# Output projection from float16 parts, a filled lead stage and a reordered list for GpSimd in a two-sublayer transformer block

### What does this kernel compute?

```python
q, k, v = x @ Wq, x @ Wk, x @ Wv            # x is the normalised input
k, v = repeat each of 4 kv heads 4 times
q, k = rope(q), rope(k)
scores = einsum('bhqd,bhkd->bhqk', q, k) / sqrt(256)
o = einsum('bhqk,bhkd->bhqd', softmax(scores), v)
attn = o.reshape(B, S, D) @ Wo

x = x + layernorm(attn(layernorm(x)))
x = x + layernorm(einsum('bsd,od->bso', layernorm(x), ternary(Wf) * alpha) + bias)
```

### Which lines change?

Four things change together.

1. In the lead stage each unit is followed by three float32 128x128 matmuls in place of one float16; in its first two steps four matmuls that sum the squares of the columns of Wo and Wv stand there instead.
2. The output projection reads float16 high and low parts of the attention output and of Wo, three products of parts for each of two row tiles: six float16 matmuls a tile where there were two float32. GpSimd makes the parts of the attention output, a copy and a subtraction for each pair of heads. Powers of two from the sums of squares scale Wo and V, and ScalarE's copy of the projection scales back. The epilogue of the very last half stays in float32.
3. The epilogue stands one step later in every half, not in one half alone.
4. The moments of the input for a coming batch row go from the second half of a batch row (8 of them at steps 5 to 10) to the first half of the next (steps 16 to 31), and its normalisation from step 18 to step 3 of the half after. V, K and Q jobs, rotations, loads and stores have other steps.

```diff
@@ -81,9 +81,9 @@
 PRO_EARLY = {13: [("XT", 0, 0), ("XT", 1, 0)], 14: [("XT", 0, 1), ("XT", 1, 1)], 19: [("K",)],
              21: [("Q", 0, 0)], 24: [("Q", 0, 1)]}
 PRO = {2: [("XT", 0, 0)], 3: [("XT", 1, 0)], 4: [("XT", 0, 1)], 5: [("XT", 1, 1)],
-       15: [("Q", 0, 0)], 16: [("K",)], 30: [("Q", 0, 1)]}
-
-PRO1 = {5: [("VT",)], 7: [("VN",)], 16: [("Q", 1, 0)], 30: [("Q", 1, 1)]}
+       16: [("Q", 0, 0)], 17: [("K",)], 31: [("Q", 0, 1)]}
+
+PRO1 = {2: [("VT",)], 4: [("VN",)], 17: [("Q", 1, 0)], 31: [("Q", 1, 1)]}
 PRO1_ALONE = {21: [("V", 0), ("V", 1)], 22: [("V", 2), ("V", 3)], 23: [("WT",)],
               25: [("Q", 1, 0)], 26: [("Q", 1, 1)]}
@@ -94,23 +94,24 @@
              25: [("FF", 0, 1)], 26: [("FF", 1, 1)], 27: [("FF", 2, 1)], 28: [("FF", 3, 1)]}
-X_MOM_FIRST, X_MOM = (0, 1, 2, 3, 4, 5, 6, 7), (5, 5, 5, 5, 8, 8, 9, 10)
+X_MOM_FIRST, X_MOM_SECOND, X_MOM = (0, 1, 2, 3, 4, 5, 6, 7), (2, 2, 2, 2, 4, 9, 9, 10), (16, 17, 21, 23, 26, 26, 31, 31)
 A_MOM, Y_MOM, F_MOM = (9, 10, 11, 11), (15, 15, 16, 16), (27, 27, 30, 30)
-INVERT, SPREAD, SCALED = {22: 0, 4: -1}, {22: 0, 4: -1}, {27: 0, 7: -1}
-
-X_NORM_FIRST, X_NORM, A_NORM, Y_NORM, F_NORM = 8, 18, 12, 17, 31
+INVERT, SPREAD, SCALED = {22: 0, 4: -1}, {22: 0, 4: -1}, {25: 0, 7: -1}
+
+X_NORM_FIRST, X_NORM_SECOND, X_NORM, A_NORM, Y_NORM, F_NORM = 8, 18, 3, 12, 17, 31
 ACT_SPLIT, BIAS = {21: 0, 23: 1}, {26: (0, 1), 28: (2, 3)}
-X_LOAD_FIRST, X_LOAD, STORE, RES_LOAD = 15, 6, 3, 10
-K_ROT, Q_ROT_FIRST, Q_ROT = 28, 22, 8
-K_SWAP = 22
-K_STAGE = 31
+X_LOAD_FIRST, X_LOAD, STORE, RES_LOAD = 15, 8, 6, 11
+K_ROT, Q_ROT_FIRST, Q_ROT = 20, 22, 8
+K_SWAP = 19
+K_STAGE = 24
 Q_STAGE, Q_LOAD, Q_LOAD_FIRST = 14, 16, 6
 V_TAKEN = {19: (0, 1), 27: (2,)}
 XT_TILES = 2
 KEY_ROWS, QUERY_ROWS = 24, 29
-ROOM = {"Q": 2, "K": 2, "VT": 3, "WO": 1, "FF": 1}
+NORM_OUT, ROOT_OUT, SCALE_OUT, PART_OUT = 3 - LEAD, 6 - LEAD, -3, -2
+ROOM = {"Q": 2, "K": 2, "VT": 3, "WO": 1, "FF": 1, "HT": 1}
 XT_JOBS = ((0, 0), (1, 0), (0, 1), (1, 1))
 X_SPLIT_FIRST, X_SPLIT = {15: (0, 1, 2, 3)}, {3: (0,), 4: (1,), 5: (2,), 6: (3,)}
 ALL = (0, 2)
@@ -142,7 +143,7 @@
     def __init__(self, b, qc, scores=True, maxima=STEPS, turned=range(1, HKV + 1), pro=None, pro1=None,
-                 epi=None, late=None, rot=None, base=0, first=0, steps=STEPS, load_x=None, mom=None, flush=True):
+                 epi=None, late=None, rot=None, base=0, first=0, steps=STEPS, load_x=None, mom=None, normed=None, flush=True):
         self.b, self.qc = b, qc
         self.scores = scores
         self.maxima = maxima
@@ -157,16 +158,19 @@
         self.rot = rot
         self.load_x = load_x
         self.mom = mom
-        self.early = pro is not None and mom is not None
-        self.x_mom = X_MOM_FIRST if self.early else X_MOM
-        self.x_norm = X_NORM_FIRST if self.early else X_NORM
+        self.normed = normed
+        self.early = pro is not None and mom == pro
+        second = mom is not None and mom == normed and not self.early
+        self.x_mom = X_MOM_FIRST if self.early else X_MOM_SECOND if second else X_MOM
+        self.x_norm = X_NORM_FIRST if self.early else X_NORM_SECOND if second else X_NORM
         self.x_load = X_LOAD_FIRST if self.early else X_LOAD
         self.x_split = X_SPLIT_FIRST if self.early else X_SPLIT
         self.flush = flush
         self.alone = not scores and not maxima
         self.very_first = scores and not flush
-        self.behind = 1 if scores and epi is not None and pro is None and pro1 is None else 0
+        self.behind = 1 if scores and epi is not None else 0
         self.last = self.alone and epi is not None
+        self.lead = not scores and not self.alone
         self.group0 = b * NGROUP + qc * HKV
         self.pair0 = b * (NGROUP // 2) + qc * (HKV // 2)
         self.place = {}
...
@@ -387,7 +407,7 @@
         def schedule(half, eng, prepare=None):
-            h = Half(0, 0, scores=False, maxima=0, turned=(), pro=0, pro1=0, mom=0, flush=False)
+            h = Half(0, 0, scores=False, maxima=0, turned=(), pro=0, pro1=0, mom=0, normed=0, flush=False)
             half(h)
             at = h.count
             if prepare:
@@ -397,16 +417,17 @@
                      load_x=1, pro1=0, flush=False)
             half(h)
             at += h.count
-            h = Half(0, 0, pro=1, mom=1, load_x=2, base=at, flush=False)
+            h = Half(0, 0, pro=1, mom=1, normed=1, load_x=2, base=at, flush=False)
             half(h)
             at += h.count
             for b in range(B - 2):
                 h = Half(b, 1, pro1=b + 1, epi=(b, 0), late=(b - 1, 1) if b > 0 else None, rot=(b + 1, 0),
-                         base=at, mom=b + 2)
+                         base=at, mom=2 if b == 0 else None, normed=b + 2)
                 half(h)
                 at += h.count
                 h = Half(b + 1, 0, pro=b + 2, epi=(b, 1), late=(b, 0), rot=(b + 1, 1),
-                         base=at, load_x=b + 3 if b + 3 < B else None)
+                         base=at, load_x=b + 3 if b + 3 < B else None,
+                         mom=b + 3 if b + 3 < B else None)
                 half(h)
                 at += h.count
             h = Half(B - 2, 1, pro1=LAST, epi=(B - 2, 0), late=(B - 3, 1), rot=(LAST, 0), base=at)
@@ -594,11 +615,17 @@
                 eng.wait_ge(ring_full, h.done("WO", ST - 1, 1))
             eng.tensor_tensor(attnT[:, pair % DT, :], pairs[:, pair % DT, :], inv_rows[:, pair % DT, :], ALU.mult)\
                .then_inc(divided, 1)
+            nth = h.pair0 + pair + 1
+            hi, lo = (attn_parts[:, m, pair % DT, :] for m in range(2))
+            eng.wait_ge(divided, nth)
+            eng.tensor_copy(hi, attnT[:, pair % DT, :]).then_inc(attn_high, 1)
+            eng.wait_ge(attn_high, nth)
+            eng.tensor_tensor(lo, attnT[:, pair % DT, :], hi, ALU.subtract).then_inc(attn_parted, 1)
         def roots(eng, h, s):
-            if h.mom is not None and s == h.x_norm:
-                join(eng, st_x, KT, x_mom, h.mom)
+            if h.normed is not None and s == h.x_norm:
+                join(eng, st_x, KT, x_mom, h.normed)
                 root(eng, st_x, KT, x_norm)
             if h.epi is not None:
                 nth = h.epi[0] * 2 + h.epi[1]
@@ -616,8 +643,8 @@
             if s in SCALED and (h.scores if SCALED[s] >= 0 else h.flush and not h.last):
                 scale_heads(eng, h, SCALED[s])
-            if h.mom is not None and s == h.x_norm:
-                normalise(eng, x_in, x_in, st_x, KT, x_norm, h.mom, KT + 1)
+            if h.normed is not None and s == h.x_norm:
+                normalise(eng, x_in, x_in, st_x, KT, x_norm, h.normed, KT + 1)
             if h.pro is not None:
                 if s in h.x_split:
                     for n in h.x_split[s]:
@@ -855,14 +882,48 @@
                 eng.tensor_copy(pick_rows, ident[:, :].rearrange("p (c j r) -> p c j r", c=ST, j=G)[:, :, :, 0:1]
                                 .broadcast_to([P, ST, G, HD])).then_inc(pick_made, 1)
+            def square_out():
+
+                eng.wait_ge(late_loaded, 4 * 16)
+                eng.wait_ge(proj_loaded, 3 * 16)
+                eng.tensor_tensor(attnT[:, :, 0:D], wo_sb[:, :, :], wo_sb[:, :, :], ALU.mult).then_inc(out_squared, 1)
+                eng.tensor_tensor(actT[:, :, 0:HKV * HD], wv_sb[:, :, :], wv_sb[:, :, :], ALU.mult).then_inc(out_squared, 1)
+
+            def root_out():
+
+                eng.wait_ge(out_normed, 2)
+                eng.tensor_scalar(out_norms[:, :], out_norms[:, :], NORM_LEAST, None, ALU.max).then_inc(out_rooted, 1)
+                eng.wait_ge(out_rooted, 1)
+                eng.tensor_tensor(out_units[:, :], out_norms[:, :], m_half[:, 0:2], ALU.pow).then_inc(out_rooted, 1)
+                eng.wait_ge(out_rooted, 2)
+                eng.tensor_scalar(out_units[:, :], out_units[:, :], ENTRY_MOST, None, ALU.mult).then_inc(out_rooted, 1)
+
+            def part_out():
+
+                eng.tensor_scalar(wo_sb[:, :, :], wo_sb[:, :, :], out_scales[:, 0:1], None, ALU.mult).then_inc(wo_scaled, 1)
+                eng.wait_ge(wo_scaled, 1)
+                eng.tensor_copy(wo_parts[:, 0, :, :], wo_sb[:, :, :]).then_inc(wo_high, 1)
+                eng.wait_ge(wo_high, 1)
+                eng.tensor_tensor(wo_parts[:, 1, :, :], wo_sb[:, :, :], wo_parts[:, 0, :, :], ALU.subtract)\
+                   .then_inc(wo_parted, 1)
+
             def take_v(h, b, g):
-                eng.tensor_copy(v_cols[:, g, :, :].rearrange("p k (c v) -> p k c v", v=2)[:, :, :, 0], v_next[:, :, g * HD:(g + 1) * HD])\
-                   .then_inc(v_ready, 1)
+                eng.tensor_scalar(v_cols[:, g, :, :].rearrange("p k (c v) -> p k c v", v=2)[:, :, :, 0],
+                                  v_next[:, :, g * HD:(g + 1) * HD], out_scales[:, 1:2], None, ALU.mult).then_inc(v_ready, 1)
             def half(h):
                 for s in h.steps:
                     if h.alone and h.pro is not None and s == h.x_norm + 1:
```

(93 more changed lines are left out.)

### Where does the old version spend its time?

One profiled execution on the slowest core, in us unless ns is written; L12 is line 12 of the kernel. 1 busy time (PEld: TensorE's weight loads), 2 busy tenths in 40 slices (PEclk: granted clock), 3 DMA queues, 4 the chain that ended last, 5 costly groups with the idle time before them and its releaser, 6 DMA issues.

```text
span 1448.2 us, 33178 instructions
## 1 busy us (share of the span) xinstructions
PE 1408.9 (97%) x12828; PEld 440.6 (30%) x12828; DVE 1328.4 (92%) x1482; ACT 1245.4 (86%) x2474; POOL 753.1 (52%) x1217
## 2 busy tenths in 40 slices
PE   7999999999999999999999999999999999999996
PEld 6122222222232223322232222322233222222235
DVE  6999999999999999999999999999999999999925
ACT  3299899898989999898998989999898989989981
POOL 5241365655564475645756555744757454363250
PEclk9599999999999999999999999999999999999999
DMA  4220122212122131312212122221311113120101
GB/s 147 72 57 27 45 72 61 68 50 72 33 80 64 46 75 43 90 36 62 68 51 82 41 65 49 81 65 42 78 30 62 46 51 79 37 67 26 34 17 45
DMA packets 72098, 83.92 MB, mean 58 GB/s; under 512 B 17316, under 2 KB 58148, under 8 KB 70500
## 3 DMA queue, kind: packets, MB, share of 16 engines
q1 hardware_dynamic: 71940, 81.79, 20.4%
HBM read 46.01 MB, written 24.63 MB: 49 GB/s over the span
## 4 chain that ended last, share of the span: by engine, by line
PE 77%; ACT 10%; DVE 7%; issue 4%; POOL 2%; DMA 0%; POOLq 0%; SPq 0%; ACTq 0%; DVEq 0%
PE pv L1089 30%; PE smax L1067 30%; ACT probs L949 7%; DVE row_max L1422 5%; PE ring L1275 5%; PE ring L1237 3%; PE ring L1129 2%; PE ring L1283 2%; ACT heads L1019 1%; PE ring L1267 1%; PE ring L1197 1%; PE ring L1220 1%; PE ring L1248 1%; ACT act L1008 1%; PE ring L1228 0%
## 5 line engine op out<-in xcount | busy, mean ns | idle before, releaser
L1422 DVE TENSOR_REDUCE row_max<-smax 128x1 f32<-128x1024 f32 x1024 | 1198.2, 1216 | 65.1 <-PE smax L1067 57.4
L949 ACT ACTIVATE probs<-ring 128x512 f32<-128x512 f32 x2048 | 1102.5, 596 | 88.1 <-PE ring L1129 58.8
L1089 PE MATMUL pv<-probs,v_cols 128*32 128x256 f32 (+1 forms) x7136 | 626.5, 423 | 10.9 <-ACT heads L1019 10.9
L1067 PE MATMUL smax<-k_rows,q_rows 48*128 48x512 f16 x2048 | 628.0, 387 | 6.4 <-DVE row_max L1422 5.1
L1129 PE MATMUL ring<-q_rows,k_rows 50*128 50x512 f16 x2048 | 628.2, 383 | 0.1
L1067 PEld LDWEIGHTS smax<-k_rows,q_rows 48*128 48x128 f16 x2048 | 114.3, 94 | 462.6 <-issue 238.1
L1089 PEld LDWEIGHTS pv<-probs,v_cols 128*32 128x32 f32 x7136 | 140.7, 108 | 356.5 <-issue 195.3
L1129 PEld LDWEIGHTS ring<-q_rows,k_rows 50*128 50x128 f16 x2048 | 128.5, 93 | 29.9 <-ACT probs L949 26.6
L595 POOL TENSOR_TENSOR attnT<-pairs,inv_rows 128x512 f32<-128x512 f32 x31 | 39.5, 1273 | 178.2 <-DMA inv_rows<-inv_sums_dram 178.2
L574 POOL TENSOR_TENSOR act<-act,bias_sb 128x256 f32<-128x256 f32 x60 | 42.4, 728 | 114.3 <-ACT act L1008 114.3
L1275 PE MATMUL ring<-wo_sb,attnT 128*128 128x256 f32 x256 | 71.4, 403 | 2.2 <-POOL attnT L595 1.0
(11 more groups left out here) (190 smaller groups left out, 1088.9 us busy)
## 6 DMA issues: line engine op xcount, KB each, us to landing
q_stage_dram<-q_parts SPq DMA_DIRECT2D x48, 256.0 KB, 2.5
q_rows<-q_stage_dram SPq DMA_DIRECT2D x30, 384.0 KB, 5.4
res<-in_L_attn_x SPq DMA_DIRECT2D x16, 512.0 KB, 4.0
pairs<-heads SPq DMA_DIRECT2D x63, 128.0 KB
inv_rows<-inv_sums_dram SPq DMA_DIRECT2D x31, 256.0 KB
out<-res SPq DMA_DIRECT2D x15, 512.0 KB, 3.2
x_in<-in_L_attn_x SPq DMA_DIRECT2D x7, 1024.0 KB, 6.7
k_rows<-k_stage_dram SPq DMA_DIRECT2D x62, 96.0 KB, 3.0
```

The costliest lines, as they stand in the source:

```text
L949: eng.activation(probs[:, s % PSLOTS, j, :], ring[:, (h.base + n) % RING, :], ACT.Exp, scale=score_unit).then_inc(ring_read, 1)
L1067: mm = eng.matmul(smax[:, side, c, :], q_rows[at:to, qc, kv * KVP + jp, qt * P:(qt + 1) * P], k_rows[at:to, kv, c * 512:(c + 1) * 512], st ...
L1089: mm = eng.matmul(pv[j * VCOLS:(j + 1) * VCOLS, cols], v_cols[:, g, kt, :], probs[:, s % PSLOTS, j, cols], start=(kt == 0 and first == 0), ...
L1422: eng.tensor_reduce(row_max[:, g % 2, at:at + 1], smax[:, side, :, :].rearrange("p c n -> p (c n)"), AX.X, ALU.max).then_inc(max_read, 1)
```

### How long did it take before?

| what | value |
|---|---|
| time, median of 3 runs | 1453.03 us (1451.99 to 1453.5) |
| the profiled execution | 1450.03 us, its span 1448.2 us |
| mean granted clock of TensorE | 0.987 of full |
| TensorE matmuls (PE) | 1408.9 us busy, 97% |
| VectorE (DVE) | 1328.4 us busy, 92% |
| ScalarE (ACT) | 1245.4 us busy, 86% |
| GpSimd (POOL) | 753.1 us busy, 52% |
| chain of waits that ended last | PE 77%, ACT 10%, DVE 7%, issue 4%, POOL 2% |

### What happened to the run time?

Change in run time: -0.22%.

| what | before | after |
|---|---|---|
| median of 20 runs | 1453.03 us | 1450.58 us |
| the profiled execution, its span | 1450.03, 1448.2 us | 1446.92, 1445.1 us |
| PE, DVE busy | 1408.9, 1328.4 us | 1410.5, 1324.4 us |
| POOL busy | 753.1 us | 826.3 us |

The ratio of after to before is 0.9978, with a 95% interval from 0.9971 to 0.9986: 3 us faster, where 17 were forecast. Four of the 20 runs took 1469.7 to 1474.4 us; the medians here are of all runs (the other 16 alone have 1450.4 us), and the ratio leaves these four out.

A forecast was written before the change was run, and what follows sets the result against it. The prediction took TensorE to bound the steps with the output projection, VectorE close behind and limiting the lead stage. From 1453 us it took 16 us for the projection and 1 us net for clock and fillers: 1436 us, range 1425 to 1449.

The forecast's parts named there:

- The saving of a projection tile: Output projection on TensorE: six float16 products take 0.78 us, not 1.12; 0.34 us less a tile, about 16 us counted.
- the engine that follows closely: Steps with the output projection: VectorE, with 5.6 and 3.4 us to spare, limits the gain to about 80% of 20 us.
- GpSimd's new splits: GpSimd in the halves: the new splits fit beside its 50 us of 86, and the later epilogue gives a step of room.
- The lead stage and the clock behind it: Full clock gives nothing in the lead stage, wins 2 us behind it; fillers and small VectorE work may give back 1 us.
- about the gap: Lead stage: fillers of 0.26 us each, three a unit, about fill TensorE's gap.
- The strongest way to a slower time: GpSimd's list late for the projection: TensorE waits about 1.5 us in each of 15 halves, giving 1460 us; slower, chance 0.10.

### Why was the prediction wrong?

The forecast was 1436 us, 17 us faster; the kernel became 3 us faster, 1450.58 us, and is outside of the range. The direction held, and TensorE's stream got shorter about as forecast; three sizes didn't hold.

**Main cause: the shorter projection ran into ScalarE, and the lead stage and one ordering clash gave back most of what was left.** In the profiled runs the 3rd to 15th halves gained 9.8 us, the lead stage lost 4.2 us and the second half 3.1 us. With the forecast's 16 us spread over the 15 halves that have the changed projection, the missing 14 us lie like this: 4.1 in the 3rd to 15th half, 4.1 in the second, 3.7 in the lead stage and the first half together, 1.0 in the last, and 1.1 ahead of the lead stage, most of it a spell at half clock that not every run of the same code has.

**The saving of a projection tile (0.34 us forecast, 16 us in all after a discount for VectorE) was mis-sized.** It was read from busy time: the float32 rows' 71.4 us over 64 tiles are 1.12 us a tile, but that counts the run-out of the last matmul, which overlaps the next one's work. From start to start the float32 tile took 1.06 us and the float16 one takes 0.77 us, near the 0.78 us forecast. So the stream saves 0.29 us. Of this 0.11 us is lost at once: the fourth score tile of the step needs a ring slot that ScalarE frees at the end of its second exponential, and the shorter projection gets there first. The step went from 3.13 to 2.95 us; one of the four in a half, where ScalarE starts its exponentials later, only to 3.08 us. On average a tile kept 0.16 us. With two of the six matmuls left out the steps did not get shorter, and in the traced one the wait for ScalarE grew to 0.39 us: that limit isn't TensorE's stream. With the projection put back to float32 and everything else kept, the kernel took 1456.28 us, some 6 us more; its projection steps alone were 8.4 us longer over 13 halves, and a DMA wait at another step, which changes from run to run, was 2.2 us shorter. So the term of 16 us was 6 us by the kernel's time, and 9.7 us by these steps carried to 15 halves. TensorE bounded the projection steps only until they were shortened. The forecast had named VectorE as the engine that follows closely; it was ScalarE, through the three ring slots.

**The rest of the new order, for which the forecast counted no gain, gave 3.9 us over 13 halves** (from the kernel before to the one with the float32 projection put back, one profiled run of each; the DMA wait named above is in it). GpSimd's new splits fitted there.

**The lead stage and the clock behind it (forecast 2 us gained, 1 us lost) cost 2.7 us: the lead stage lost 4.2 us, the first half gained 1.45 us.** I took 0.26 us a filler and called three of them "about the gap", without adding them up beside the unit's own matmuls: 0.53 us plus three times 0.29 us is 1.40 us, and VectorE needs only 1.19 us. TensorE became the limit. With two fillers the stage took 28.13 us instead of 32.41 us. The full clock bought 1.45 us in the first half at best, and did not always last: in three of four profiled runs with three fillers it fell for 3.4 to 6.8 us behind the lead stage, and the first half took 81.95 to 83.24 us. With one float16 matmul a unit and the clock at half until 71 us, the first half was 82.64 us against 81.5 us.

**The strongest way to a slower time, GpSimd late for the epilogue, did happen, but once and elsewhere.** I expected it at the projection of every half, for 1.5 us each. It came in the second half alone, at the transposes, because the input normalisation stands ahead of the epilogue's at the same step: step 21 took 6.88 us instead of 2.84 us, 2.5 us of it waiting and a part of the rest at half clock. With the input normalisation two steps later the half fell from 87.14 to 83.31 us and the kernel took 1443.39 us. The medians differ by 7 us. Runs with the same mean clock differ by 4 to 5 us, close to what this clash cost in the traces; the rest goes with a lower clock in most runs of the kernel after, and why those runs have it stays open.

### What carries over to other kernels?

Price a change of one job by start-to-start distances within the step, and then ask which other engine frees the next buffer: here, on a TensorE at 97%, a saving of 0.29 us in the stream kept 0.16 us on average, because the ring slot that ScalarE's two exponentials free came 0.11 us or more after the tile that wanted it. Filler work must fit its gap at the lower clock too, not only at the higher one. And when one list serves two chains, look for the single iteration in which a moved item meets another: a schedule that is right in 14 halves can cost 4 us in the 15th.

### What did the runs show of the hardware?

Float32 fillers meant to keep the clock up can hold the kernel down. When the clock fell in the lead stage of one profiled run with two fillers a unit, TensorE stayed at 0.50 (1.2 GHz) for 51 us, with units of 2.11 us in place of 1.18 us; the records show it busy for 10.00 us of 10 in each window from 50 to 80 us. The lead stage took 46.28 us, 18 us more than at full clock. This run took 1460.9 us, and six more of the 12 runs of its kernel took 1459.5 to 1461.6 us at nearly its mean clock (0.978 to 0.980 against 0.979). With one float16 matmul a unit the clock falls to half as well, but there is room for it (1.18 us a unit at 0.50): none of six runs was long, and none of 62 runs of the kernel before (1456.7 us at most). With two fillers 11 of 24 runs were long, with three 9 of 46, four of these with the projection put back to float32 (1477 to 1482 us). The Trainium skill (TensorE: Matmul & The Clock Gate, "What's actually happening") says that "the default state is throttled, and activity releases the throttle"; in this trace activity that the records show as unbroken from 50 to 80 us went with a clock that stayed at 0.50, so the measurement decides.

The four runs of the changed kernel at 1469.7 to 1474.4 us, with mean clocks of 0.974 to 0.977, are probably the same thing with three fillers. No run here shows it, as none of the long ones with three fillers was traced. As an estimate, a filler at half clock takes (2.11 - 0.96) / 2 = 0.57 us, so a unit with three takes 2.7 us, 1.3 us more than at full clock, and 20 units 26 us; 19 to 24 us more than the middle of the other 16 runs (1450.4 us) were measured.
